# Forming v for two row tiles at a time by seven products, in a transformer layer on eight cores

**Profiler page.** The page is one execution under the profiler, slowest core; times in us unless marked ns, Lnnn a source line. Parts: engine busy times, 40 slices in busy tenths (PEclk is TensorE's granted clock), DMA queues, the critical chain, the costliest instruction groups (busy, mean ns, idle before and its releaser), DMA issues.

```text
span 1419.1 us, 19846 instructions; the slowest of 8 cores (1409.2 to 1419.1 us)
## 1 busy us (share of the span) xinstructions
PE 1391.0 (98%) x6528; PEld 635.1 (45%) x6528; DVE 825.3 (58%) x1304; ACT 355.8 (25%) x579; POOL 154.8 (11%) x214
## 2 busy tenths in 40 slices
PE   6999999999999999899999999999999999999997
PEld 2444444444444444344444444444444444444443
DVE  0104333323443456577787778777776677777775
ACT  1133222222222113233322222223332121111111
POOL 5001101011101239600000000000000000000000
PEclk9999999999999999999999999999999999999999
DMA  9946844568865969312343554454246955555551
GB/s 142 165 97 130 178 108 112 116 116 167 195 137 114 174 133 129 107 47 71 82 132 105 149 123 119 123 142 115 62 147 198 292 204 199 197 200 198 199 200 74
DMA packets 144179, 202.10 MB, mean 142 GB/s; under 512 B 74960, under 2 KB 110288, under 8 KB 141008
## 3 DMA queue, kind: packets, MB, share of 16 engines
q1 hardware_dynamic: 126800, 145.77, 34.9%
q0 software_dynamic: 17280, 55.06, 22.5%
HBM read 141.03 MB, written 78.12 MB: 154 GB/s over the span
## 4 chain that ended last, share of the span: by engine, by line
PE 90%; DMA 3%; SPq 3%; POOL 2%; DVE 1%; issue 0%; ACT 0%; DVEq 0%; POOLq 0%; ACTq 0%
PE PS L321 36%; PE PS L394 19%; PE PS L275 8%; PE PS L249 8%; PE PS L259 8%; PE PS L295 7%; PE PS L234 4%; SPq L848 3%; DMA hb<-hdram 1%; DMA wk<-wkt 1%; DMA rb<-ybf 1%; DMA hdram<-hst 0%; POOL ys L765 0%; POOL rb L769 0%; POOL ra L768 0%
## 5 line engine op out<-in xcount | busy, mean ns | idle before, releaser
L555 DVE TENSOR_REDUCE nmax<-PS 128x1 f32<-128x128 f32 (+15 forms) x32 | 41.3, 1291 | 177.7 <-PE PS L275 177.7
L275 PE MATMUL PS<-xT,qT 128*128 128x512 bf16 (+3 forms) x640 | 124.7, 347 | 0.0
L295 PE MATMUL PS<-v,ET 128*128 128x512 bf16 x544 | 122.3, 379 | 0.0
L249 PE MATMUL PS<-xT,A 128*128 128x512 bf16 x512 | 115.1, 379 | 1.1 <-DVE B L505 1.1
L259 PE MATMUL PS<-B,xT 128*128 128x512 bf16 x512 | 115.7, 379 | 0.0
L321 PE MATMUL PS<-rb,wa 128*128 128x512 bf16 x384 | 100.3, 384 | 3.9 <-POOL rb L769 3.9
L321 PE MATMUL PS<-ra,wb 128*128 128x512 bf16 x384 | 99.6, 382 | 0.0
L321 PE MATMUL PS<-ys,wa 128*128 128x512 bf16 x384 | 98.5, 379 | 0.5 <-DVE hst L593 0.5
L321 PE MATMUL PS<-ra,ws 128*128 128x512 bf16 x384 | 98.5, 379 | 0.2 <-DVE tmp L579 0.2
L321 PE MATMUL PS<-rb,ws 128*128 128x512 bf16 x384 | 98.5, 379 | 0.0
L321 PE MATMUL PS<-ys,wb 128*128 128x512 bf16 x384 | 98.5, 379 | 0.0
(11 more groups left out here) (118 smaller groups left out, 1762.3 us busy)
## 6 DMA issues: line engine op xcount, KB each, us to landing
hdram<-hst SPq DMA_DIRECT2D x48, 512.0 KB, 3.3
hb<-hdram SPq DMA_DIRECT2D x16, 1536.0 KB, 7.2
xr<-x SPq DMA_DIRECT2D x32, 512.0 KB, 4.1
ydram<-xr SPq DMA_DIRECT2D x32, 512.0 KB, 3.0
xd<-ydram SPq DMA_DIRECT2D x32, 512.0 KB, 7.6
out<-xd SPq DMA_DIRECT2D x32, 512.0 KB, 3.0
wdx<-wst POOLq DMA_DIRECT2D x12, 896.0 KB, 4.1
xT<-xt POOLq DMA_DIRECT2D x8, 1024.0 KB, 30.5
```

Of the source, the lines that this page charges most:

```text
L249: mm = e.matmul(bank(4 + (n + 1) % 2), A[:, dc, m * P:(m + 1) * P], xT[G % NXT][:, dc, :], start=dc == 0, stop=dc == ND - 1)
L275: mm = e.matmul(bank(c, w), q[:, dc, j * P:(j + 1) * P], xT[(4 * s + c) % NXT][:, dc, 0:w], start=dc == 0, stop=dc == ND - 1)
L295: mm = e.matmul(bank(b0 + h), ET[u % NE][:, k, :], V[(s * NT + k) % NV][:, h * 512:(h + 1) * 512], start=k == 0, stop=k == t)
L555: e.reduce_max(nmax[:, u % 4:u % 4 + 1], PS[:, 0:(u % NT + 1) * P], axis=AX.X, negate=True).then_inc(dve_nmax, 1)
```

**Timings so far.**

| what | before |
|---|---|
| median of 3 runs | 1417.56 us (1416.55 to 1425.14) |
| the profiled execution's own time | 1420.64 us |
| its span, slowest core | 1419.1 us |
| spans of the 8 cores | 1409.2 to 1419.1 us |
| TensorE matmul busy | 1391.0 us (98%) |
| VectorE busy | 825.3 us (58%) |
| ScalarE busy | 355.8 us (25%) |
| GpSimd busy | 154.8 us (11%) |

**Computes.**

```python
q = jnp.einsum('bse,ek->bsk', x, Wq)
k = jnp.einsum('bse,ek->bsk', x, Wk)
v = jnp.einsum('bse,ev->bsv', x, Wv)
scores = jnp.einsum('bqk,bsk->bqs', q, k)
...
attn = jax.nn.softmax(scores * Wq.shape[1] ** (-0.5), axis=-1)
out = jnp.einsum('bqs,bsv->bqv', attn, v)
return jnp.einsum('bqv,vo->bqo', out, Wo)
...
gate = jnp.einsum('bsd,hd->bsh', x, wg)
up = jnp.einsum('bsd,hd->bsh', x, wu)
h = jax.nn.silu(gate) * up
return jnp.einsum('bsh,dh->bsd', h, wd)
...
x = _layernorm(x + _L0_attn_ref(x, L0_attn_Wq, L0_attn_Wk, L0_attn_Wv, L0_attn_Wo), axis=-1)
x = _layernorm(x + _L0_ffn_ref(x, L0_ffn_w_gate, L0_ffn_w_up, L0_ffn_w_down), axis=-1)
```

**Modification.** Two row tiles of x and the matrix B are each cut in four blocks. Seven products of blocks, some of them of sums or differences, give the v of both tiles. VectorE forms the sums of B once (`BS`, and two differences in place) and those of x for each pair (`x_sums`), and adds the products together (`v_pair`); ScalarE makes three of the copies. A pair is formed at the first of its two steps (every second step up to 24, then 25, 26 and 27). The y pieces start at step 18 and not 10, the buffers of the first column blocks lie elsewhere, and GpSimd sums three column blocks of y where it summed two. The first three weight pairs take turns in another order, and GpSimd sums the third pair too. Two smaller parts: the sums of h for the second block of the down projection come after the first block, and the last tile's final normalisation and its store are each cut in two halves.

```diff
-ITS = ([(hp, tp) for tp0 in (0, 2) for hp in (0, 1) for tp in (tp0, tp0 + 1)]
-       + [(hp, tp) for hp in range(2, NHP) for tp in range(NTP)])
+ITS = ([(0, 0), (1, 0), (2, 0), (0, 1), (1, 1), (2, 1), (0, 2), (0, 3), (1, 2), (1, 3), (2, 2), (2, 3)]
+       + [(hp, tp) for hp in range(3, NHP) for tp in range(NTP)])
...
-LEAD = 10
+LEAD = 18
+
+
+PAIR_STEP = [2 * p for p in range(13)] + [25, 26, 27]
+V_MM = 7
+V_ACT = 3
+V_DVE = 4
...
+    BS = [at(f"bs{i}", o * KB, [P, 4, 512], BF16) for i, o in enumerate((170, 174, 178))]
+    XS = [at(f"xs{i}", o * KB, [P, 5, 4, P], BF16) for i, o in enumerate((182, 198))]
+    VT = [at(f"vt{i}", o * KB, [P, 512], F32) for i, o in enumerate((187, 203))]
...
-        def project_v(u):
-            c = (u % 4) * P
-            for h in range(2):
-                n = v_index(u, h)
-                e.wait_ge(act_proj, n - 1)
-                for dc in range(ND):
-                    mm = e.matmul(bank(4 + (n + 1) % 2), xT[(u // 4) % NXT][:, dc, c:c + P],
-                                  B[:, dc, h * 512:(h + 1) * 512], start=dc == 0, stop=dc == ND - 1)
-                mm.then_inc(pe_proj, 1)
+        def project_v(n, u):
+
+            G = n // 2
+            x = xT[G % NXT]
+            c0, c1 = (2 * n % 4) * P, (2 * n % 4 + 1) * P
+            sx = XS[n % 2]
+            p, q, r = bank(4), bank(5), bank(6)
+            lo, hi = slice(0, 512), slice(512, D)
+
+            def product(out, a, b, start):
+                for dc in range(4):
+                    mm = e.matmul(out, a[:, dc, :], b[:, dc, :], start=start and dc == 0, stop=dc == 3,
+                                  skip_group_check=not start)
+                mm.then_inc(pe_v, 1)
+
+            if n == 0:
+                e.wait_ge(dve_bs, 1)
+            e.wait_ge(dve_xs, n + 1)
+            e.wait_ge(act_proj, q_index(u // 4 + 1, 2 * (u % 4) + 1) + 1)
+            if n > 0:
+                e.wait_ge(dve_v, V_DVE * n)
+            product(p, x[:, 0:4, c0:c0 + P], B[:, 0:4, hi], True)
+            product(q, x[:, 4:8, c1:c1 + P], B[:, 4:8, lo], True)
+            if u >= LAG + 1:
+                e.wait_ge(dve_res, u - LAG)
+            product(r, sx[:, 0], BS[0], True)
+            e.wait_ge(act_v, V_ACT * n + 1)
+            product(p, sx[:, 1], B[:, 4:8, hi], False)
+            e.wait_ge(dve_v, V_DVE * n + 1)
+            product(q, sx[:, 2], B[:, 0:4, lo], False)
+            e.wait_ge(act_v, V_ACT * n + 2)
+            product(p, sx[:, 3], BS[1], False)
+            e.wait_ge(act_v, V_ACT * n + 3)
+            product(q, sx[:, 4], BS[2], False)
...
             e.wait_ge(et_in[u % NE], 16 * (u // NE + 1))
-            e.wait_ge(act_proj, v_index(u, 1) + 1)
+            e.wait_ge(act_v, V_ACT * (u // 2 + 1))
+            e.wait_ge(dve_v, V_DVE * (u // 2 + 1))
+            if u + LAG in PAIR_STEP:
+                e.wait_ge(dve_v, V_DVE * pairs_to(u + LAG) - 2)
             if u == NU - 2:
-                e.wait_ge(act_proj, v_index(NU - 1, 1) + 1)
+                e.wait_ge(act_v, V_ACT * NU // 2)
+                e.wait_ge(dve_v, V_DVE * NU // 2)
             elif u == NU - 1:
                 e.wait_ge(dve_res, NU - 2)
...
-            project_v(u)
+            if u in PAIR_STEP:
+                project_v(PAIR_STEP.index(u), u)
             scores(u)
             if u >= LAG:
                 attend(u - LAG)
...
-                evict(v_index(u, h), V[u % NV][:, h * 512:(h + 1) * 512])
+            if u in PAIR_STEP:
+                n = PAIR_STEP.index(u)
+                e.wait_ge(pe_v, V_MM * n + 1)
+                if n >= 2:
+                    e.wait_ge(dve_v, V_DVE * (n - 1))
+                e.copy(VT[n % 2][:], bank(4)).then_inc(act_v, 1)
+                e.wait_ge(pe_v, V_MM * n + 4)
+                e.copy(V[2 * n % NV][:, 512:D], bank(4)).then_inc(act_v, 1)
+                e.wait_ge(pe_v, V_MM * n + 5)
+                e.copy(V[(2 * n + 1) % NV][:, 0:512], bank(5)).then_inc(act_v, 1)
...
+        def v_pair(n):
+            T = VT[n % 2]
+            p, q, r = bank(4), bank(5), bank(6)
+            e.wait_ge(pe_v, V_MM * n + 2)
+            e.wait_ge(act_v, V_ACT * n + 1)
+            e.tensor_tensor(T[:], q, T[:], ALU.add).then_inc(dve_v, 1)
+            e.wait_ge(pe_v, V_MM * n + 3)
+            e.wait_ge(dve_v, V_DVE * n + 1)
+            e.tensor_tensor(T[:], r, T[:], ALU.add).then_inc(dve_v, 1)
+            e.wait_ge(pe_v, V_MM * n + 6)
+            e.wait_ge(dve_v, V_DVE * n + 2)
+            e.tensor_tensor(V[2 * n % NV][:, 0:512], T[:], p, ALU.subtract).then_inc(dve_v, 1)
+            e.wait_ge(pe_v, V_MM * n + 7)
+            e.tensor_tensor(V[(2 * n + 1) % NV][:, 512:D], T[:], q, ALU.subtract).then_inc(dve_v, 1)
+
+        def x_sums(n):
+            G = n // 2
+            c0, c1, c2 = (2 * n % 4) * P, (2 * n % 4 + 1) * P, (2 * n % 4 + 2) * P
+            x, sx = xT[G % NXT], XS[n % 2]
+            a11, a12, a21, a22 = x[:, 0:4, c0:c1], x[:, 4:8, c0:c1], x[:, 0:4, c1:c2], x[:, 4:8, c1:c2]
+            e.wait_ge(xt_in[G % NXT], 16 * (G // NXT + 1))
+            if n >= 2:
+                e.wait_ge(pe_v, V_MM * (n - 1))
+            e.tensor_tensor(sx[:, 0], a11, a22, ALU.add)
+            e.tensor_tensor(sx[:, 1], a11, a12, ALU.add)
+            e.tensor_tensor(sx[:, 2], a21, a22, ALU.add)
+            e.tensor_tensor(sx[:, 3], a22, a12, ALU.subtract)
+            e.tensor_tensor(sx[:, 4], a11, a21, ALU.subtract).then_inc(dve_xs, 1)
+
+        x_sums(0)
+        b11, b12, b21, b22 = B[:, 0:4, 0:512], B[:, 0:4, 512:D], B[:, 4:8, 0:512], B[:, 4:8, 512:D]
+        e.wait_ge(act_wp, 16)
+        e.wait_ge(dve_wp, 16)
+        e.tensor_tensor(BS[0][:], b11, b22, ALU.add)
+        e.tensor_tensor(BS[1][:], b21, b22, ALU.add)
+        e.tensor_tensor(BS[2][:], b11, b12, ALU.add)
+        e.tensor_tensor(b12, b12, b22, ALU.subtract)
+        e.tensor_tensor(b21, b21, b11, ALU.subtract).then_inc(dve_bs, 1)
+        x_sums(1)
         for u in range(NU):
+            if u in PAIR_STEP:
+                v_pair(PAIR_STEP.index(u))
...
-            if 20 <= u < 25:
-                y_sum(0, u - 20)
+            if u in PAIR_STEP and PAIR_STEP.index(u) + 2 < NU // 2:
+                x_sums(PAIR_STEP.index(u) + 2)
             if u >= NU - 5:
-                y_sum(1, u - (NU - 5))
+                y_sum(0, u - (NU - 5))
...
-            if blk + 1 < NBLK:
+            if 1 <= blk < NBLK - 1:
...
-                h_sums(blk + 1, (2, 3, 4))
+                h_sums(blk + 1, (2, 3, 4) if blk else range(5))
...
+                load_w(1)
             if u >= LAG:
                 attended(u - LAG)
             if u >= NU - 3:
-                for op in ((0, 1), (2, 3), (4,))[u - (NU - 3)]:
-                    w_sum(0, op)
-        e.wait_ge(pe_proj, v_index(NU - 1, 1) + 1)
-        load_w(1)
-        for u in range(NU - LAG, NU):
-            attended(u)
-        for op in range(5):
-            w_sum(1, op)
-        e.wait_ge(pe_att, NU)
+                for hp, op in (((0, 0), (0, 1), (0, 2)), ((0, 3), (0, 4), (1, 0), (1, 1)),
+                               ((1, 2), (1, 3), (1, 4)))[u - (NU - 3)]:
+                    w_sum(hp, op)
+        e.wait_ge(pe_sc, NU)
         load_w(2)
-        y_sums(2)
-        y_sums(3)
+        attended(NU - 2)
+        w_sum(2, 0)
+        w_sum(2, 1)
+        attended(NU - 1)
+        w_sum(2, 2)
+        w_sum(2, 3)
+        w_sum(2, 4)
+        for tp in range(1, NTP):
+            y_sums(tp)
...
-            if LEAD <= u < LEAD + 20:
+            if u >= LEAD:
                 y_piece(u - LEAD)
         e.wait_ge(pe_sc, NU)
-        for r in range(20, 28):
+        for r in range(NU - LEAD, 28):
```

More of the change, by code:

```diff
@@ L44, with pairs_to @@
 D_DVE = 8
-LEAD = 10
-def q_index(G, m):
[L50 to L59, removed]
+LEAD = 18
[3 more added lines that the diff above has]
+V_DVE = 4
+def q_index(G, m):
+    return ND * G + m
+def pairs_to(u):
+    return sum(1 for t in PAIR_STEP if t <= u)
 def build_program():
@@ L116, in build_program @@
     ET = [at(f"ET{i}", o * KB, [P, NT, P], BF16) for i, o in enumerate((158, 162, 166))]
-    WA = [at(f"wa{i}", o * KB, [P, 2, ND, P], BF16) for i, o in enumerate((14, 28, 150))]
-    WB = [at(f"wb{i}", o * KB, [P, 2, ND, P], BF16) for i, o in enumerate((18, 32, 162))]
+    BS = [at(f"bs{i}", o * KB, [P, 4, 512], BF16) for i, o in enumerate((170, 174, 178))]
+    XS = [at(f"xs{i}", o * KB, [P, 5, 4, P], BF16) for i, o in enumerate((182, 198))]
+    VT = [at(f"vt{i}", o * KB, [P, 512], F32) for i, o in enumerate((187, 203))]
+    WA = [at(f"wa{i}", o * KB, [P, 2, ND, P], BF16) for i, o in enumerate((14, 28, 154))]
+    WB = [at(f"wb{i}", o * KB, [P, 2, ND, P], BF16) for i, o in enumerate((18, 32, 166))]
     WS = [[at(f"ws{i}{j}", (o + 2 * j) * KB, [P, 2, 4, P], BF16) for j in range(3)]
           for i, o in enumerate((22, 36, 70))]
-    ra = [at(f"ra{i}", o * KB, [P, ND, 512], BF16) for i, o in enumerate((170, 78, 198, 94))]
```

(90 more changed lines are left out.)

**Estimate beforehand.** TensorE was taken to bound the kernel in the attention stage: 1417.6 - 13.8 (fewer matmuls) - 6.4 (old waits) + 5 (new waits) = 1402.4 us, 8 times in 10 between 1395 and 1411 us.

**After the run.** New time over old: 1.0159, so slower.

| what | after |
|---|---|
| median (kernel before, same chip: 1417.69 us) | 1442.55 us |
| ratio to the kernel before | 1.0159, 95% interval 1.0132 to 1.0186 |
| the profiled execution's own time | 1443.51 us |
| its span, slowest core | 1441.7 us |
| TensorE matmul busy | 1374.5 us (95%) |

A forecast was written before the change was run, and what follows sets the result against it.

The forecast's parts named there:

- 13.8 us for fewer matmuls: v in attention: 28 matmuls per pair instead of 32, 96.6 us in all instead of 110.4, so 13.8 us leave TensorE.
- at the same rate 6.04 us: v in attention: a pair's 28 matmuls run at the rate of 3.45 us per 16, so 6.04 us a pair.
- 5 us allowed for new waits: Attention: 5 us added for a late first addition or q copies where sequences begin, and uncovered softmax in the last four tiles.
- 4.3 us estimated: VectorE's added work per pair: four evictions of about 0.69 us and five short sums of 0.3 us each, 4.3 us.
- 6.4 us for two old waits: Two TensorE waits go: 3.9 us for GpSimd's sums of y and 2.5 us at the head of the down projection.
- The last four tiles: End of attention: no projection is left there to cover the softmax; its waits share the 5 us allowance.
- The way in which it was said to end slower: Each of 16 pairs waits about 1.5 us mid-products for VectorE, y transposes cost as before: about 1428 us.

**Why the prediction was wrong.**

It said 1402.4 us, 1% faster; measured were 1442.55 us, 1.6% slower.

**The main cause** is new waits of TensorE that come from the order of commands: 15.1 us, 0.94 us ahead of each of 16 pairs, because v's first product waited for a PSUM copy that only the second product needs; and 8.8 to 17.8 us, depending on the core, at the turn to gate and up, because GpSimd's in-order program had the sums of a weight pair still being loaded (18.9 us) ahead of the last row tile's scale. With the first wait split and the weight sums moved behind the scale and behind one set of y sums, and nothing else changed, the kernel took 1421.8 us, 1.0002 of the kernel before. The split alone gave 1435.6 us, the reordering alone 1433.0 us.

**13.8 us for fewer matmuls: too high.** The matmuls did go from 32 to 28 a pair, but "at the same rate 6.04 us" did not hold. A pair takes 6.32 us of TensorE's time, 6.28 us with the split wait: one product in the first case, two in the second, start 0.12 us late behind a copy that ends just then, and the rest of the 6.32 us goes with the wait ahead. The saving is 9.3 to 9.9 us, and the 15.1 us ahead of the pairs are more than that.

**5 us allowed for new waits: the step that failed.** The forecast looked for them on VectorE, in late copies of q where sequences begin, and in the last four tiles, where no projection covers the softmax. VectorE's busy time did grow by 68 us, and a pair cost it 4.9 us (4.3 us estimated; the short sums took 0.42 us and not 0.3 us), but its additions make TensorE wait 3.5 us in all, and only once the q wait is split. In its place the copies of q were late at each of the 16 pairs, 15.1 us in all, and GpSimd's part in the turn to gate and up, which no term named, cost 8.8 to 17.8 us. What was not done is to go through the new program wait by wait: the copy of a result produced just before costs its 0.6 us and the way there and back each time, however idle the engines are, and can be read off the listing. Nor was GpSimd's queue gone through in order, with the time at which each load would land.

**6.4 us for two old waits: right, for the core it was read from.** The wait at the down projection went from 2.5 to 0.7 us (from between 0.9 and 5.5 us on the other cores), and the stretch up to the last matmul became 3.0 us shorter. The halved last norm saved 0.9 us that no term of the sum held. GpSimd's 3.9 us were a wait of the slowest core alone in that profile (0 or 0.6 us on the other seven), worth 6.6 us there with the slow matmuls behind it, so the other cores had nothing to gain from it.

**The last four tiles were named, but mis-sized.** On the slowest core TensorE stands 6.5 us there, 4.6 us for the transposed attention weights and 1.9 us for VectorE's residual, so that they alone use up the 5 us. On the eight cores it stands 4.5 to 9.2 us for the transposed weights, and not at all before. Both weight pairs are now asked for in the same step, and the transpose right behind them lands 20.9 us after its issue (14.0 us at the longest before). That the second pair is the reason is the nearest reading and was not shown by taking it away; asking for it one step later made things worse: the transpose landed after 36.8 us and the kernel took 1434.8 us.

With the two order faults mended, v saves 9.9 us. Against that stand 3.5 us of waits for VectorE's additions, 9.2 us on the slowest core for the transposed weights and 3.0 us of slow matmuls behind these, so attention is still 7.9 us longer than before (about 2 us of it unexplained). Gate and up are 3.3 us and the down projection with the end 4.0 us shorter, and the kernel comes out level.

**The way in which it was said to end slower** (VectorE's fixed order makes each pair wait 1.5 us in the middle of its products, 1428 us) had the right form, a small wait in each of 16 pairs, at the wrong engine and place: 0.94 us ahead of the first product, for ScalarE.

**What to carry to other kernels.**

A wait on a result that the same engine has only just produced costs a full copy and the way there and back every time (here 0.94 us for a copy of 0.58 us): wait for the operand or the bank that the next instruction really touches, and put work between. In an engine that runs in order, set nothing that waits for a transfer ahead of a small operation that others wait for; fill that time with work whose data are there. A saving of a few matmuls per unit is to be held against the new waits per unit, in the same units, before it is multiplied by their number.

**What the runs showed of the hardware.**

A transpose of the attention weights (SyncE's queue) that shared the DMA engines with weight loads of GpSimd's queue landed, at the longest on each of the eight cores, after 12.8 to 14.9 us with one pair ahead of it, 19.2 to 21.9 us with two pairs ahead of it, and 29.1 to 36.8 us with one pair ahead and one behind it (4.7 us on the slowest core), where the median on the slowest cores is 3.9 to 4.5 us; loads issued later delay it too.

A wait of TensorE can cost more than it lasts: in the kernel before, a wait of 3.9 us was followed by matmuls at a granted clock of 0.50 (the lower of its two levels) that cost 2.7 us more, and after the change one of 17.8 us by 2.3 us more. The waits of 0.93 us ahead of the pairs were not followed by such a stretch: in one pair (458.7 to 465.0 us) the granted clock was 1.00.
